# A decoder kernel on one core: the products of dt, x and B in the Mamba scan all on DVE, and B read from PSUM

### What is the reference?

```
dt = softplus(dt @ W_dt + b_dt)
A = -exp(A_log)
def step(h, inp):
    dA = exp(dt_t[..., None] * A)
    dBx = dt_t[..., None] * B_t[:, None, :] * x_t[..., None]
    h = dA * h + dBx
    y_t = sum(h * C_t[:, None, :], axis=-1)
    return (h, y_t)
y = ys + xc * Dp
y = y * silu(z)
return y @ W_out
```

### What does the change do?

All 32 products with B are made on DVE, one unit ahead of the scan, from B in PSUM. The copy of B into SBUF, its buffer and the two semaphores of Pool's products are gone; Pool keeps the products with C. The order of the pieces on each engine is left as it stands.

```diff
-        csb, bsb = in_x(11792, (2, T)), in_x(12304, (2, T))
+        csb = in_x(11792, (2, T))
...
 # SyncE: spreading the rows of dt times x
-                    if k >= SLOTS and k % 4 == 3:
-                        sp.wait_ge(dbx_pool, at(i, UNITS // 4, (k - SLOTS) // 4 + 1))
-                    elif k >= SLOTS:
-                        sp.wait_ge(dbx, at(i, 24, (k - SLOTS) // 4 * 3 + k % 4 + 1))
+                    if k >= SLOTS:
+                        sp.wait_ge(dbx, at(i, UNITS, k - SLOTS + 1))
...
 # ACT, ahead of the decays
-                act.wait_ge(xdbl, at(i, 3, 3))
-                f(bsb, bank(2), ACT.Copy).then_inc(b_sb, 1)
...
 # Pool
-                def product(k):
-                    if k == 3:
-                        pool.wait_ge(dbx, at(i, 24, 1))
-                        for stored_rows in dt_stored:
-                            pool.wait_ge(stored_rows, at(i, 32, 32))
-                    elif k >= HSLOTS:
-                        pool.wait_ge(y_ps, at(i, 8, k // 4 - 1))
-                    pool.wait_ge(rep_dtx[k % SLOTS], at(i, 64, 16 * (k // SLOTS + 1)))
-                    nc.gpsimd.tensor_tensor(hbuf[k % HSLOTS], dtx_rep[k % SLOTS].unsqueeze(1).to_broadcast([P, 2, T]), bsb,
-                                            ALU.mult).then_inc(dbx_pool, 1)
-
-                product(3)
                 for k in range(UNITS):
-                    if k % 4 == 2 and k + 5 < UNITS:
-                        product(k + 5)
                     pool.wait_ge(h_ready, at(i, UNITS, k + 1))
...
 # DVE
                 def product(k):
-                    if k % 4 == 3:
-                        return
                     v.wait_ge(rep_dtx[k % SLOTS], at(i, 64, 16 * (k // SLOTS + 1)))
...
-                v.wait_ge(b_sb, i + 1)
+                v.wait_ge(xdbl, at(i, 3, 3))
                 product(0)
...
-                    if k % 4 == 3:
-                        v.wait_ge(dbx_pool, at(i, UNITS // 4, k // 4 + 1))
-                    else:
-                        v.wait_ge(dbx, at(i, 24, k // 4 * 3 + k % 4 + 1))
+                    v.wait_ge(dbx, at(i, UNITS, k + 1))
```

More of the change, by code:

```diff
@@ L166, in build @@
         hmq = sb("hmq", (P, 4))
-        RX, RY = 12816, 9216
+        RX, RY = 12304, 9216
         region_x = sb("region_x", (P, RX))
@@ L269, in build @@
         batch_done = sem("batch_done")
-        b_sb, dbx_pool = sem("b_sb"), sem("dbx_pool")
         class Attention:
@@ L388, in first_half @@
                 sp.wait_ge(decay_ready, at(i, UNITS, UNITS))
-                sp.wait_ge(dbx, at(i, 24, 24))
-                sp.wait_ge(dbx_pool, at(i, UNITS // 4, UNITS // 4))
+                sp.wait_ge(dbx, at(i, UNITS, UNITS))
                 for row, name in ((fb1, "fb1"), (ln2g, "ln2g"), (ln2b, "ln2b")):
```

### Where does the old version spend its time?

The page is one execution under the profiler, slowest core; times in us unless marked ns, Lnnn a source line. Parts: engine busy times, 40 slices in busy tenths (PEclk is TensorE's granted clock), DMA queues, the critical chain, the costliest instruction groups (busy, mean ns, idle before and its releaser), DMA issues.

```text
span 3930.8 us, 58912 instructions
## 1 busy us (share of the span) xinstructions
PE 3268.8 (83%) x22402; PEld 2239.9 (57%) x22402; DVE 2816.5 (72%) x5072; ACT 2015.3 (51%) x4658; POOL 799.3 (20%) x644
## 2 busy tenths in 40 slices
PE   2558989798898989889788998979889898988877
PEld 1335656566565655656556565655656565565555
DVE  5687687867778686777868778776877868677622
ACT  2346455554645546455554645555464555645432
POOL 1313050310405022040401305031040502204000
PEclk8779999998999989999998999989999899999987
DMA  5112141413314131241313214041321413123110
GB/s 196 62 59 90 47 132 44 140 55 104 104 46 132 44 125 70 73 135 46 113 63 111 84 52 152 20 142 52 112 96 46 132 44 130 65 83 119 46 41 17
DMA packets 205692, 336.50 MB, mean 86 GB/s; under 512 B 23968, under 2 KB 175008, under 8 KB 190688
## 3 DMA queue, kind: packets, MB, share of 16 engines
q1 hardware_dynamic: 205408, 332.72, 24.7%
HBM read 311.66 MB, written 20.97 MB: 85 GB/s over the span
## 4 chain that ended last, share of the span: by engine, by line
PE 51%; DVE 25%; ACT 11%; issue 5%; POOL 3%; SPq 3%; DMA 2%; DVEq 0%; POOLq 0%; ACTq 0%
PE ps L869 8%; DVE region_x L1483 6%; PE ps L638 5%; PE ps L930 4%; PE ps L619 4%; PE ps L815 3%; PE ps L796 3%; POOL region_x L1262 3%; DVE region_x L1463 3%; SPq L330 2%; PE ps L784 2%; PE ps L650 2%; DVE nm L1504 2%; ACT ps L1041 2%; PE ps L829 2%
## 5 line engine op out<-in xcount | busy, mean ns | idle before, releaser
L1262 POOL TENSOR_TENSOR region_x<-region_x 128x512 f32<-128x512 f32 x512 | 645.3, 1275 | 218.5 <-DVE region_x L1483 217.9
L1254 POOL TENSOR_TENSOR region_x<-region_x 128x512 f32<-128x512 f32 x128 | 162.9, 1272 | 2585.8 <-DMA rows_of_dt<-region_x 2506.0
L1041 ACT ACTIVATE ps<-region_x,aneg 128x255 f32<-128x255 f32 x1024 | 444.5, 473 | 407.0 <-DVE region_x L1483 312.5
L1483 DVE TENSOR_TENSOR_SCAN region_x<-ps,region_x 128x512 f32<-128x512 f32 x512 | 614.4, 1213 | 28.4 <-ACT ps L1041 26.6
L1504 DVE TENSOR_REDUCE nm<-ps 128x4 f32<-128x1024 f32 x256 | 306.7, 1218 | 43.5 <-PE ps L619 38.7
L869 PE MATMUL ps<-xTy,wide 128*128 128x256 f32 x1280 | 334.2, 420 | 0.0
L1347 DVE TENSOR_TENSOR xh<-ps,xh 128x512 f32<-128x512 f32 x80 | 55.2, 690 | 368.3 <-PE ps L930 162.2
L1605 DVE TENSOR_REDUCE rmax<-ps 128x4 f32<-128x1024 f32 x128 | 153.7, 1222 | 203.0 <-PE ps L796 201.6
L869 PEld LDWEIGHTS ps<-xTy,wide 128*128 128x128 f32 x1280 | 264.5, 212 | 50.1 <-issue 7.0
L1168 ACT ACTIVATE region_y<-ps,rmax 128x256 f32<-128x256 f32 x512 | 234.9, 482 | 64.9 <-DVE rmax L1605 64.9
L619 PE MATMUL ps<-region_y 64*128 64x256 f32 x1024 | 171.8, 475 | 114.6 <-DVE VP L1590 52.4
(11 more groups left out here) (247 smaller groups left out, 6642.7 us busy)
## 6 DMA issues: line engine op xcount, KB each, us to landing
region_x<-rows_of_dt SPq DMA_DIRECT2D x1024, 128.0 KB, 2.9
wide<-in_wgate SPq DMA_DIRECT2D x16, 1280.0 KB, 5.3
wide<-in_wup SPq DMA_DIRECT2D x16, 1280.0 KB, 8.1
down<-in_wmoe SPq DMA_DIRECT2D x16, 1280.0 KB, 5.6
wide<-in_wq SPq DMA_DIRECT2D x16, 1024.0 KB, 4.9
wide<-in_wk SPq DMA_DIRECT2D x16, 1024.0 KB, 7.8
wide<-in_wv SPq DMA_DIRECT2D x16, 1024.0 KB, 10.0
down<-in_wo SPq DMA_DIRECT2D x16, 1024.0 KB, 8.5
```

Of the source, the lines that this page charges most:

```text
L1041: last = f(ps[:, 1 + 2 * (k % 2), half * T + 1:(half + 1) * T], dt_rep[k % SLOTS][:, 1:T], ACT.Exp, scale=aneg[:, k, half:half + 1])
L1262: nc.gpsimd.tensor_tensor(hbuf[k % HSLOTS], hbuf[k % HSLOTS], csb, ALU.mult).then_inc(hc_ready, 1)
L1483: nc.vector.tensor_tensor_scan(flat(hbuf[k % HSLOTS]), ps[:, 1 + 2 * (k % 2), :], flat(hbuf[k % HSLOTS]), 0.0, ALU.mult, ALU.add).then_inc ...
```

### What were the times without the change?

| before | |
|---|---|
| median of 3 runs | 3932.6 us |
| the profiled execution, its span | 3932.63 us, 3930.8 us |
| busy PE, DVE, ACT, POOL | 3268.8, 2816.5, 2015.3, 799.3 us (83%, 72%, 51%, 20%) |
| Pool's product with B (L1254), 128 of them | 162.9 us |
| DVE's product with B (L1463), 384 of them | 255.2 us |
| DVE's scan (L1483), 512 of them | 614.4 us |
| Pool's product with C (L1262), 512 of them | 645.3 us |
| chain that ended last, by engine | PE 51%, DVE 25%, ACT 11%, issue 5%, POOL 3% |

### What was predicted before the run?

The prediction took DVE to bound the kernel where the change acts: +77 us of products, less 17 us of filled waits and 9 us of gaps, gave +51 us, so 3984 us, range 3958 to 4006 us.

### Did it help?

The kernel now needs 0.99% more time.

The changed kernel takes 3972.1 us (median of 4 runs, 3967.0 to 3977.2) against 3932.8 us for the kernel before (median of 4 runs): +39.3 us, ratio 1.0099 with a 95% interval of 1.0085 to 1.0113.

The account below looks back on a forecast made before the run.

Parts of the forecast that it names:

- DVE bounds the scan: Scan beside the other stream's self-attention: both want DVE, busy 9.99 us of 10; work added there lengthens the kernel.
- Pool's time is off the path: Pool in the scan: DVE's scans hold it up, so saving 128 products of 1272 ns mostly gains nothing.
- The rival, that the relief of Pool outweighs DVE's extra work: PE's queue ahead of L563: half of 80.4 us of waits for Pool ends, 3892 us; chance of faster 0.05.
- The price of a product: DVE's queue in the scan: a product between two scans adds 0.60 us, 128 of them 77 us.
- The waits filled: DVE ahead of the scans: moved products fill waits for ACT's decays and end-of-scan gaps, giving back 17 and 9 us.
- The 17 us: Part of 26.6 us of DVE's waits for ACT's decay, mostly between adjacent scans, filled by products set there.
- The 9 us: Gaps at the scan's end, 0.76 us in the later stretch: over half a microsecond per sequence should vanish.
- All other waits of DVE: DVE outside the waits for ACT and the end-of-scan gaps: no term in the sum of +51 us.
- The upper end of the range: Whole kernel, 4006 us: the case where all 77 us of products on DVE stay.
- the lower end: Whole kernel, 3958 us: the waits for ACT all vanish and PE's slack takes more.
- The copy of B: ACT in the scan: one copy per sequence is taken off an engine far from busy; no term in the sum.

### Why was the prediction right, and which terms were mis-sized?

The prediction was slower, 3984 us with a range of 3958 to 4006 us; measured are 3972.1 us, against 3932.8 us for the kernel before. The main cause of the outcome is the one that it gave: DVE bounds the scan, and the 128 products that moved from Pool to DVE lengthen its queue. With those products left out on both engines the kernel took 3923.4 us; with DVE making them, 3972.1 us, so they cost 48.7 us there, and 9.8 us where Pool made them (3933.1 us for the kernel before in the same series). The difference of the two is the 39 us.

**DVE bounds the scan: right.** It was busy 9.99 us of ten in the middle of a scan before and 10.00 us after, and a second 128 products on DVE, made into a spare buffer, cost another 63.0 us.

**Pool's time is off the path: right for its work, with a small exception for its order.** With 128 multiplications put back into Pool's queue that wait for nothing, the changed kernel took 3969.7 us against 3972.1 us: the saving of Pool's time bought nothing. But Pool's products had also waited for their rows. Of the 32 units of a scan, Pool's product of unit 7 stood ahead of the product with C of unit 2. That held up PE's sum over the first four units, and the attention matmuls behind it. Moving that one product behind the products with C of units 2 and 3 in the kernel before gave 3926.6 us, ratio 0.9978 (0.9967 to 0.9989). In the Trainium skill, the page "PSUM — Partial Sum Buffer", section "Engine vs sequencer instructions", says that the queues of ScalarE, VectorE and GpSimdE are strict FIFO and that matmuls start in program order. The traces agree: the product with C of unit 2 began at 1215.93 us, behind the product of unit 7, though its scan had ended at 1207.96 us.

**The rival, that the relief of Pool outweighs DVE's extra work: its mechanism is there, its size was not.** It took half of PE's 80.4 us of waits for Pool, 40 us, as gain. Leaving out Pool's products was worth 9.8 us, and the sum of the prediction had no term for it. PE's waits for Pool did fall to 53.9 us with the change, but they are a poor measure: with the second 128 products on DVE they were 72.4 us, with nothing more on Pool. Whether the relief is worth the same 10 us once DVE makes all products is not settled: with Pool's old waits and as many products put back into the changed kernel the time was 3975.8 us (3964.2 to 3981.4).

**The price of a product, 0.60 us from the distance between scans, 77 us in all: right for the product, too high by 15 us for DVE's queue.** The profiled executions show 62.3 us more of DVE's busy time, 0.49 us per product. The products themselves lengthened it by 73.6 us, 0.58 us each. Against that stand two things that the prediction had at nothing. A scan that had begun after a wait did not overlap the instruction in front of it and now does, which saves 3.1 us over all scans. And small layer norm instructions of the other stream, 128x2, which stood in DVE's queue until a running product of Pool's had ended, stood there 5.4 us less, because they now fall at a later point of that product (0.88 us in place of 1.28 us, once per scan); that is a change of position and not a gain that the change aimed at. The last 2.8 us are spread over many lines.

**The waits filled, 17 us and another 9 us: right in sum.** The scans' wait for ACT's decays fell from 26.6 to 2.2 us, so 24.4 us were filled, where 26 us were forecast. The 17 us were given for places where a scan follows a scan directly, and those waits went from 15.4 to 1.0 us. The 9 us were given as gaps at the end of the scan, read from 0.76 us of idle time in a late stretch; 0.72 us of it were one wait of a scan for its decay, which stood there in 15 of the 16 scans, 10.6 us in all, and is gone. So the 9 us were no term beside the waits for ACT but part of them, and these waits did not arise mostly between two adjacent scans, as was said, but there for a little over half (15.4 of 28.4 us). That such filling is what made the first products cheap is borne out by the second 128: 64.9 us more of DVE's busy time, hardly any wait left to fill, and 63.0 us of cost in place of 48.7 us.

**All other waits of DVE, which the prediction left as they were, changed by 0.5 us in sum; that was luck.** The waits ahead of the attention's row maxima gave 9.2 us and those ahead of products of the mixture of experts 5.6 us, but DVE waited 58.4 us in place of 46.2 us for PE's last sums of the scan, and 3.2 us more ahead of its residual adds. The last sum had started behind an idle PE, with 2.65 us of wait for DVE, in 15 of 16 scans before; after, it stood directly behind matmuls of the cross-attention in 12 of 16, and DVE waited 3.8 to 4.0 us.

The forecast was 77 - 17 - 9 = 51 us; the profiled executions show 62.3 - 24.4 - 0.5 = 37.4 us. Nearly all of the miss is the first term. The upper end of the range was meant to be the case that all 77 us stay, which would be 3932.6 + 77 = 4009.6 us and not 4006; the lower end has no sum. PE's busy time rose by 11.2 us at a slightly lower granted clock (0.920 against 0.924); whether this has a part in the 39 us was not tested.

**The copy of B: right that it does not matter.** With ACT's copy and DVE's wait for it put back, the changed kernel took 3971.8 us.

### What carries over to other kernels?

An engine with 20% busy time can still be the right place for work if the engine that would take it over is the one that the stage waits for: read the busy share of the receiving engine in the stage, not over the launch (DVE 72% over the launch, 100% in the scan). From the price of the moved work take off what it fills, and look for it in the waits of the stage where it goes; that gift is given once. A gap that a window shows may be one of those waits, so find in the timeline what ended it before it gets a term of its own. In a queue that another engine waits for, put work that waits for a transfer behind the work whose inputs are there.

### What did the runs show of the hardware?

DVE's scans and products did not run faster with Pool less busy: the scan of 128x512 took 1213 ns on average before and 1215 ns after, the product 668 and 666 ns, with Pool 20% and 16% busy over the launch. In the kernel before, the 303 scans that started while a product of Pool's ran took 1217 ns in the median, the other 209 took 1215 ns. In the Trainium skill, "GPSIMD Engine Reference", section "Specifications", Pool shares its SBUF interfaces with VectorE, with contention for DVE instructions in a 2-port perf mode or with two SBUF inputs. The scan and the product read one input from SBUF and one from PSUM, and the trace agrees in that it shows no contention for them.

The trace shows the other case too. The layer norm of the other stream has three small DVE instructions, 128x2, whose inputs both lie in SBUF. They take 0.16 us, but one that started while a product of Pool's ran ended 13 to 25 ns after that product, in 15 cases before and 15 after. In one of the scans before, the first to meet it had started 5 ns after Pool's product and took its 0.16 us, and the one behind it was held. With the second 128 products on DVE the meeting came near the end of Pool's product, again in 15 scans, and the instruction took 0.27 to 0.28 us. First the kernel before, then the kernel after:

```profile
1268.72 1.27 POOL L1262 TENSOR_TENSOR region_x<-region_x 128x512 f32<-128x512 f32 x1 [0.44 <-DVE region_x L1483]
1268.72 1.28 DVE L1332 SCALAR_TENSOR_TENSOR y_nt<-y_nt,y_rstd 128x2 f32<-128x2 f32 x1
```

```profile
1281.72 1.28 POOL L1241 TENSOR_TENSOR region_x<-region_x 128x512 f32<-128x512 f32 x1 [0.44 <-DVE region_x L1457]
1282.14 0.88 DVE L1310 SCALAR_TENSOR_TENSOR y_nt<-y_mv,y_rstd 128x2 f32<-128x2 f32 x1
```

This happened once per scan in 15 of 16 scans (beside the first scan no other stream runs), and such time counts as busy time of DVE. So a DVE instruction of 0.16 us held up DVE's queue for the whole of a Pool instruction of 1.27 us.

Pool multiplied a 128x512 f32 tile by itself in 1042 ns, and two different tiles in 1274 ns.
